# Group 0's value projection moved behind the first half of its guard scores, and ScalarE's query copy ahead of its value spread

## The chip, the cores and the metric

The kernel runs on one NeuronCore of a Trainium2 chip. The number that counts is the device time of one execution in microseconds (us). The profile is one execution of the same program, recorded by the hardware profiler; its times count from the start of its span.

The engines have short names in it: PE is TensorE's matrix multiplication and PEld its weight loads, DVE is VectorE, ACT is ScalarE, POOL is GpSimd and SP is SyncE, which only starts transfers here.

## The reference

One layer of gated cross attention with a mixture-of-experts block behind it, on 128 sequences of 64 tokens with 128 channels, in fp32:

```python
x = x + tanh(g_xattn[0]) * xattn(layernorm(x), ctx_1024, Wq, bq, Wkv, bkv, Wo, bo)
x = x + tanh(g_ffn[0])   * ffn(layernorm(x), gate_W, gate_b, wi_W, wi_b, wo_W, wo_b, lora_A, lora_B)

# xattn: 16 heads of 8 channels
q = (query @ Wq + bq);  k, v = split(context @ Wkv + bkv)
out = softmax(q k^T * 8**-0.5) v @ Wo + bo
# ffn: top-1 of 8 experts by gate logits; each expert is the shared base plus its own rank-4 LoRA
inter = relu(x @ wi_W^T + wi_b + lora_of_the_chosen_expert(x));  out = inter @ wo_W^T + wo_b
```

## The kernel before

The 128 sequences are worked in 16 **groups** of 8 (512 tokens: 4 pairs of sequences with 64 tokens each). A group passes through the stages below, and several groups are in flight at a time, one stage apart.

For the attention of a group: its rows are normalised (`ln1_all` on VectorE, `rstd1_of` on GpSimd, `ln1_apply` on ScalarE). Rows and context are transposed on TensorE (`transpose_x`, `transpose_c`) and copied out of PSUM by ScalarE (`copy_xnT`, `copy_cT`). Three projections follow on TensorE: `project_k`, `project_v`, `project_q`. ScalarE evacuates them: `k_bias` writes the keys, `v_spread` the values (two instructions of 64 partitions), `q_half` an fp16 copy of the queries, and four `q_by_head` the queries masked by head.

**Guard scores** come ahead of the real scores: `guard_scores` forms approximate scores from the fp16 queries and fp16 keys (`k_by_head` on VectorE masks them), in two halves, and VectorE's `maxima` takes the row maxima of each half. Both halves use the same PSUM tile `s_ps`, so the second half waits for the maxima of the first. `guard_transpose` turns the maxima, `copy_mT` copies them, and `scores` subtracts them in PSUM by a matmul (L1167) before it adds the real scores (L1174). `exps` (ScalarE), `products` (TensorE), `invert_sums` and `normalise` (VectorE) and `project_o` close the attention; the feed-forward block follows two groups later.

**What sets the order.** Nothing is scheduled by a program: each engine has its own hand-written list of steps in three parts, `head()`, `body(d)` for d = 3 to 14, and `tail()`. An engine runs its list in the order written, and semaphores tie the engines together. On TensorE the last argument of a step names further semaphores that must be reached, usually that the PSUM bank's last reader is done. `keep_busy(ps, n)` issues n multiplications of the identity by itself into a bank whose contents nobody needs; they compute nothing that is used. In the trace an fp32 product shows as two instructions (x2 for one 512-wide projection, x32 for the 16 products of `project_v`, x16 for eight of `keep_busy`), a transpose as one per block (x4).

The change touches the start of `head()` alone. The steps of group 0 that matter there, with their lines in the trace: `project_v` L1129, `project_k` L1118, `transpose_x` L1093, `transpose_c` L1101, `project_q` L1110, `guard_scores` L1143, `keep_busy` L1310 on TensorE; `k_bias` L528, `copy_xnT` L500, `v_spread` L538, `q_half` L513, `copy_cT` L507, `q_by_head` L519, `ln1_apply` L482, `gate_tanhs` L588 and L589, `copy_mT` L546 on ScalarE. Three waits of later steps of TensorE's list tie them together:

```python
transpose_x(group(1), bank[2], [(q16_ready, qm_ready, group(0))])   # after group 0's last q_by_head
turn_gate(bank[3], [(vb_ready, group(1))])                          # after group 1's v_spread
scores(group(0), 0, [(max_ready[1], group(0))])                     # after turn_gate, and copy_mT
```

`turn_gate` (L1296, L1297) transposes the gate's weights and turns the value bias into a part of the output bias.

Of the kernel before, what the change touches and what calls it, by code (L numbers as in the profile page):

```python
# [56 lines left out]
def group(n):  # L57

    return Group(n) if 0 <= n < NG else None
# [10 lines left out]
def reach(engine, sem, count):  # L70

    if count > 0:
        engine.wait_ge(sem, count)
# [6 lines left out]
def build(nc, x, ctx_in, g_xattn, g_ffn, Wq, bq, Wkv, bkv, Wo, bo, gate_W, gate_b, wi_W, wi_b, wo_W, wo_b,  # L80
          lora_A, lora_B, row_masks, wo_rows, rank, out):
    with ExitStack() as ctx:
# [3 lines left out]
        def sem(name):  # L86
            return ctx.enter_context(nc.semaphore(name))
# [91 lines left out]
        bank = [ctx.enter_context(nc.psum_tensor(f"bank{n}", [P, 512], F32)) for n in range(4)]  # L179
# [43 lines left out]
        cT_copied = sem("cT_copied")  # L223
# [7 lines left out]
        vb_ready = sem("vb_ready")  # L231
# [241 lines left out]
        def _(act):  # L473
# [22 lines left out]
            @of_group  # L496
            def copy_xnT(i, ps):
                act.wait_ge(xnT_done, i.n + 1)
                reach(act, q_done, i.n)
                act.activation(xnT[:, :], ps[:, :], ACT.Copy).then_inc(xnT_copied, 1)  # L500

            @of_group
            def copy_cT(i, ps):
                act.wait_ge(cT_done, i.n + 1)
                reach(act, k_done, i.n)
                reach(act, v_done, i.n)
                act.activation(cT[:, :], ps[:, :], ACT.Copy).then_inc(cT_copied, 1)  # L507

            @of_group
            def q_half(i, ps):  # L510
                act.wait_ge(q_done, i.n + 1)
                reach(act, g_done, 2 * i.n)
                act.activation(q16[:, :], ps[:, :], ACT.Identity, bias=bqc).then_inc(q16_ready, 1)  # L513
# [16 lines left out]
            @of_group  # L530
            def v_spread(i, ps):
                if i.n == 0:
                    act.wait_ge(vb_zeros, 2)
                act.wait_ge(v_done, i.n + 1)
                reach(act, pv_done[1], i.n - 1)
                for h in range(2):
                    rows = slice(64 * h, 64 * h + 64)
                    last = act.activation(vb[rows, i.parity, :, 0:2 * J:3, h * D:(h + 1) * D],  # L538
                                          ps[rows, :].rearrange("k (e j d) -> k e j d", j=J, d=D), ACT.Copy)
                last.then_inc(vb_ready, 1)  # L540
# [35 lines left out]
            def copy_biases(ps):  # L576
                act.wait_ge(bias_done, 1)
                act.activation(biasc[:, :], ps[:, 0:3 + NF], ACT.Copy).then_inc(bias_ready, 1)

            def mask_q_bias():  # L580
                act.wait_ge(bias_ready, 1)
                act.wait_ge(bias_loaded, ALL_BIAS)
                act.activation(bqm[:, :], headm, ACT.Copy, scale=bqc).then_inc(bqm_ready, 1)
                act.wait_ge(bqm_ready, 1)
# [24 lines left out]
            def head():  # L609
                copy_cT(group(0), bank[3])  # L610
                copy_biases(bank[1])
                mask_q_bias()
                ln1_apply(group(0))
                k_bias(group(0), bank[1])
                copy_xnT(group(0), bank[2])
                v_spread(group(0), bank[3])
                q_half(group(0), bank[2])
                copy_cT(group(1), bank[1])
                q_by_head(group(0), 0, bank[2])
                q_by_head(group(0), 3, bank[2])  # L620
                ln1_apply(group(1))
                q_by_head(group(0), 2, bank[2])
                q_by_head(group(0), 1, bank[2], True)
                gate_tanhs()
                v_spread(group(1), bank[3])
                copy_mT(group(0), bank[0])
                k_bias(group(1), bank[1])
                exps(group(0), 0)
                copy_xnT(group(1), bank[2])
                exps(group(0), 1)  # L630
                q_by_head(group(1), 3, bank[2])
                exps(group(0), 2)
                copy_cT(group(2), bank[0])
                q_half(group(1), bank[2])
                exps(group(0), 3)
                ln1_apply(group(2))
                q_by_head(group(1), 2, bank[2])
                k_bias(group(2), bank[1])
                q_by_head(group(1), 1, bank[2])
                q_by_head(group(1), 0, bank[2], True)  # L640
                copy_xnT(group(2), bank[3])
                v_spread(group(2), bank[1])
                copy_mT(group(1), bank[2])
                scale_wo()
                q_half(group(2), bank[3])
                exps(group(1), 0)
                copy_cT(group(3), bank[1])
                take_wo(bank[0])
                exps(group(1), 1)
                q_by_head(group(2), 2, bank[3])  # L650
                q_by_head(group(2), 0, bank[3])
                take_lora_high(bank[0])
                ln2_apply(group(0))
                exps(group(1), 2)
                copy_x2nT(group(0), bank[0])
                take_wi(bank[1])
                exps(group(1), 3)
                q_by_head(group(2), 1, bank[3])
                q_by_head(group(2), 3, bank[3], True)
                k_bias(group(3), bank[1])  # L660
                ln1_apply(group(3))
                copy_mT(group(2), bank[1])
                v_spread(group(3), bank[0])
                exps(group(2), 0)
                copy_cT(group(4), bank[1])
                copy_xnT(group(3), bank[0])
                exps(group(2), 1)
                copy_laT(group(0), bank[1])
                q_half(group(3), bank[0])
                exps(group(2), 2)  # L670
                relu(group(0), 2, bank[1])
                relu(group(0), 3, bank[3])
                exps(group(2), 3)
                k_bias(group(4), bank[1])
                ln2_apply(group(1))
                relu(group(0), 0, bank[3])
                relu(group(0), 1, bank[2])
                q_by_head(group(3), 1, bank[0])
                copy_x2nT(group(1), bank[3])
                q_by_head(group(3), 2, bank[0])  # L680
                q_by_head(group(3), 3, bank[0])
                q_by_head(group(3), 0, bank[0], True)
                ln1_apply(group(4))
                v_spread(group(4), bank[1])
                copy_mT(group(3), bank[3])
                copy_xnT(group(4), bank[3])
                copy_laT(group(1), bank[1])
                exps(group(3), 0)
                relu(group(1), 0, bank[3])
                relu(group(1), 3, bank[1])  # L690
                relu(group(1), 2, bank[2])
                exps(group(3), 1)
                relu(group(1), 1, bank[3])
# [29 lines left out]
            def tail():  # L723
# [15 lines left out]
                relu(group(15), 1, bank[1])  # L739

            head()
            for d in range(FIRST_BODY, LAST_BODY + 1):
                body(d)
# [335 lines left out]
        def _(pe):  # L1079
# [40 lines left out]
            @of_group  # L1120
            def project_v(i, ps, users):
                if i.n == 0:
                    pe.wait_ge(wkv_loaded, 16)
                pe.wait_ge(cT_copied, i.n + 1)
                evacuated(users)
                wv = wkv[:, C:2 * C].rearrange("c (a h d) -> c h a d", h=2, d=D)
                for e in range(2 * NP):
                    for h in range(2):
                        last = pe.matmul(ps[64 * h:64 * h + 64, e * S:(e + 1) * S], cT[:, e * S:(e + 1) * S],  # L1129
                                         wv[:, h], start=True, stop=True)  # L1130
                last.then_inc(v_done, 1)
# [174 lines left out]
            def keep_busy(ps, times, users=()):  # L1306

                evacuated(users)
                for _ in range(times):
                    pe.matmul(ps[:, 0:P], ident[:, :], ident[:, :], start=True, stop=True)  # L1310
# [3 lines left out]
            def head():  # L1314
# [1 line left out]
                transpose_c(group(0), bank[3], ())  # L1316
                keep_busy(bank[1], 2)
                turn_biases(bank[1], ())
                keep_busy(bank[3], 2, [(cT_copied, group(0))])
                project_v(group(0), bank[3], [(cT_copied, group(0))])  # L1320
                project_k(group(0), bank[1], [(bias_ready, group(0))])
                transpose_x(group(0), bank[2], ())
                transpose_c(group(1), bank[1], [(kT_ready, group(0))])
                project_q(group(0), bank[2], [(xnT_copied, group(0))])
                guard_scores(group(0), 0, ())
                keep_busy(bank[3], 8, [(vb_ready, group(0))])
                guard_scores(group(0), 1, [(max_ready[0], group(0))])
                project_v(group(1), bank[3], [(vb_ready, group(0))])
                project_k(group(1), bank[1], [(cT_copied, group(1))])
# [209 lines left out]
```

## Time and profile before

| | |
|---|---|
| median of 3 runs | 395.03 us |
| lowest and highest | 392.41 and 395.7 us |
| the profiled execution's own time | 394.62 us |
| its span | 392.8 us |
| PE busy | 375.5 us, 96% of the span |
| ACT busy | 288.9 us, 74% |
| DVE busy | 278.9 us, 71% |
| chain that ended last | PE 91%, DVE 3%, ACT 2% |

The span runs from the first to the last instruction; the profiled execution's own time is 1.82 us longer. A busy share over the whole span mixes the start, where the engines still wait for each other, with the long middle, so the rows further down are taken by stretch.

### The profile page before, as it was taken

To read this page: it belongs to the slowest core of one execution; us is meant where nothing else is said; L and a number is where in the kernel's file an instruction comes from. 1 tells how busy PE (TensorE), PEld (TensorE's weight loads), DVE (VectorE), ACT (ScalarE), POOL (GpSimd) and SP (SyncE) were. 2 spreads that over 40 slices of the span, in tenths; PEclk is the share of its full clock that TensorE was granted. 3 is DMA by queue.
4 is the path that set the end of the run, shared out by engine and by line. 5 is a ranking of instruction groups with operands and counts; after the bars stand their busy time and mean duration, and the time that the engine had idled before them with its cause. 6 is when DMAs were issued, how large, how long until landed. Compare 5 with 4: busy or idle time off the path is not lost.

```text
span 392.8 us, 17658 instructions
## 1 busy us (share of the span) xinstructions
PE 375.5 (96%) x7666; PEld 257.3 (66%) x7666; DVE 278.9 (71%) x672; ACT 288.9 (74%) x537; POOL 85.2 (22%) x108
## 2 busy tenths in 40 slices
PE   7878899999999999999999999999999999989886
PEld 6555575858576676857667585857667585746664
DVE  6568977877767776776777678677767867674830
ACT  4787998787787878688787778878878886847242
POOL 4111312050222222031222203122221302211111
PEclk9999999999999999999999999999999999999999
DMA  6511100020111101010110201111100100000001
GB/s 174 92 55 32 55 12 23 3 82 4 55 30 58 29 31 57 2 57 28 58 31 29 57 3 55 32 55 30 41 19 13 47 3 29 3 28 6 28 2 53
DMA packets 31787, 14.74 MB, mean 38 GB/s; under 512 B 5807, under 2 KB 31582, under 8 KB 31710
## 3 DMA queue, kind: packets, MB, share of 16 engines
q1 hardware_dynamic: 31264, 13.40, 12.0%
q8 instruction: 61, 1.00, 1.0%
q10 hardware_dynamic: 446, 0.20, 0.2%
q14 instruction: 16, 0.13, 0.1%
HBM read 9.41 MB, written 4.19 MB: 35 GB/s over the span
## 4 chain that ended last, share of the span: by engine, by line
PE 91%; DVE 3%; ACT 2%; issue 2%; DMA 1%; POOL 0%; SPq 0%; DVEq 0%; ACTq 0%; POOLq 0%
PE bank L1265 16%; PE bank L1246 14%; PE bank L1190 8%; PE s_ps L1174 8%; PE bank L1195 7%; PE bank L1129 4%; PE bank L1207 4%; PE s_ps L1167 4%; PE bank L1118 4%; PE bank L1110 4%; PE bank L1253 3%; PE s_ps L1143 3%; PE bank L1227 2%; PE bank L1216 2%; PE bank L1093 2%; PE bank L1101 2%
## 5 line engine op out<-in xcount | busy, mean ns | idle before, releaser
L800 DVE TENSOR_REDUCE mx<-s_ps 128x32 bf16<-128x2048 f32 x32 | 73.5, 2298 | 28.0 <-PE s_ps L1143 27.9
L554 ACT ACTIVATE pf<-s_ps 128x512 f32<-128x512 f32 x128 | 69.4, 595 | 21.8 <-PE s_ps L1174 21.2
L807 DVE RECIPROCAL linv<-bank 128x256 f32<-128x256 f32 x32 | 56.1, 1753 | 21.5 <-PE bank L1195 21.5
L1246 PE MATMUL bank<-x2nT,wit 128*128 128x512 f32 x128 | 68.6, 619 | 1.4 <-ACT hid L574 0.9
L1265 PE MATMUL bank<-wot,hid 128*128 128x128 f32 x504 | 66.4, 281 | 0.9 <-ACT hid L574 0.9
L1265 PEld LDWEIGHTS bank<-wot,hid 128*128 128x128 f32 x504 | 59.7, 191 | 5.2 <-issue 4.5
L405 POOL TENSOR_TENSOR rstd<-var,half_power 128x4 f32<-128x4 f32 x32 | 33.8, 1057 | 127.7 <-DVE var L769 127.7
L434 POOL TENSOR_TENSOR x1b<-x,wobs 128x512 f32<-128x512 f32 x16 | 20.4, 1278 | 156.3 <-DVE ot L887 156.3
L574 ACT ACTIVATE hid<-bank,biasc 128x512 f32<-128x512 f32 x64 | 43.7, 686 | 13.8 <-PE bank L1253 13.6
L519 ACT ACTIVATE qm<-bank,bqm,masks 128x512 f32<-128x512 f32 x64 | 47.9, 784 | 0.0
L1174 PE MATMUL s_ps<-qm,kT 32*64 32x128 f32 x2048 | 42.3, 270 | 0.0
L1190 PE MATMUL bank<-pf,vb 128*32 128x64 f32 x2048 | 35.5, 221 | 0.6 <-issue 0.6
L1190 PEld LDWEIGHTS bank<-pf,vb 128*32 128x32 f32 x2048 | 30.2, 110 | 7.2 <-issue 6.8
L1174 PEld LDWEIGHTS s_ps<-qm,kT 32*64 32x64 f32 x2048 | 33.6, 131 | 0.0
L1195 PE MATMUL bank<-pf,ones 128*32 128x256 f32 x512 | 33.6, 379 | 0.0
L1167 PEld LDWEIGHTS s_ps<-mT,pick 32*64 32x64 bf16 x512 | 8.0, 101 | 34.7 <-issue 18.7
L538 ACT ACTIVATE vb<-bank 64x512 f32<-64x512 f32 x32 | 18.9, 592 | 15.5 <-PE bank L1129 15.3
L793 DVE TENSOR_SCALAR km<-kT,masks 128x512 f16<-128x512 f32 x64 | 27.8, 498 | 2.9 <-ACT kT L528 2.9
L823 DVE TENSOR_TENSOR x<-bank,xb 128x512 f32<-128x512 f32 x16 | 11.1, 691 | 23.6 <-PE bank L1207 23.6
L1246 PEld LDWEIGHTS bank<-x2nT,wit 128*128 128x128 f32 x128 | 20.7, 189 | 9.9 <-issue 6.2
L482 ACT ACTIVATE x2n<-x,shift,rstd 128x128 f32<-128x128 f32 x64 | 26.2, 485 | 0.4 <-POOL shift L407 0.4
L482 ACT ACTIVATE xn<-xt,shift,rstd 128x128 f32<-128x128 f32 x64 | 26.4, 498 | 0.0
(106 smaller groups left out, 546.3 us busy)
## 6 DMA issues: line engine op xcount, KB each, us to landing
xt<-in_x SPq DMA_DIRECT2D x16, 256.0 KB, 2.8
ct<-in_ctx SPq DMA_DIRECT2D x16, 256.0 KB, 2.8
out<-ot SPq DMA_DIRECT2D x15, 256.0 KB, 2.3
wirows<-in_L_ffn_wi_W SPq DMA_DIRECT2D x1, 256.0 KB
worows<-in_L_ffn_wo_W SPq DMA_DIRECT2D x1, 256.0 KB
out<-ot SPq DMA_DIRECT2D x1, 192.0 KB, 2.1
wkv<-in_L_xattn_Wkv ACTq DMA_DIRECT2D x1, 128.0 KB, 2.8
wq<-in_L_xattn_Wq ACTq DMA_DIRECT2D x1, 64.0 KB, 5.4
```

The costliest lines, as they stand in the source:

```text
L405: pool.tensor_tensor(to[:, :], var[:, :], half_power[:, :], ALU.pow).then_inc(done, 1)
L482: last = act.activation(to[:, p, :], src[:, p, :], ACT.Identity, bias=shift[:, p:p + 1], scale=rstd[:, p:p + 1])
L519: last = act.activation(qm[:, i.parity, j, :], ps[:, :], ACT.Identity, bias=bqm[:, j:j + 1], scale=headm[:, j:j + 1])
L554: act.activation(pf[:, p, :, b].rearrange("k g j q -> k g (j q)"), s_ps[:, :, b * J * S:(b + 1) * J * S], ACT.Exp, scale=SCALE).then_inc(( ...
L574: act.activation(hid[:, f, :], ps[:, :], ACT.Relu, bias=wibc[:, f:f + 1]).then_inc(relu_done[f], 1)
L800: dve.tensor_reduce(mx[:, :, :].rearrange("q j (g r) -> q g r j", g=GH)[:, :, 2 * m:2 * m + 2, :], s_ps[:, :, :].rearrange("q g (r j k) -> ...
L807: dve.reciprocal(linv[:, 2 * m:2 * m + 2, :].rearrange("c p t -> c (p t)"), ps[:, 2 * P:4 * P]).then_inc(linv_ready[m], 1)
L1174: last = pe.matmul(s_ps[64 * h:64 * h + 64, g, b * J * S:(b + 1) * J * S], kT[rows, i.parity, cols], qm[rows, i.parity, h::2, cols], start ...
L1190: pe.matmul(ps[32 * g:32 * g + 32, (2 * r + b) * S:(2 * r + b + 1) * S], vb[:, i.parity, (2 * p + b) * GH + g, 2 * j:2 * j + 2, :].rearran ...
L1195: last = pe.matmul(ps[32 * g:32 * g + 32, 2 * P:4 * P], ones[:, 2 * j:2 * j + 2, :].rearrange("k a d -> k (a d)"), pf[:, 2 * m:2 * m + 2, ...
L1246: pe.matmul(ps[:, :], wit[:, f * P:(f + 1) * P], x2nT[:, :], start=True, stop=False, skip_group_check=True)
L1265: last = pe.matmul(ps[:, p * P:(p + 1) * P], hid[:, f, p * P:(p + 1) * P], wot[:, f, :], start=(f == 0), stop=(f == NF - 1))
```

## The change

In TensorE's `head()` group 0's `project_v` leaves its place ahead of `project_k` and goes behind the first half of group 0's guard scores. The two `keep_busy` multiplications ahead of it stay, but write another bank and lose their wait. The eight `keep_busy` multiplications between the two halves of the guard scores become three, in another bank, without the wait for `vb_ready`. In ScalarE's `head()` group 0's `q_half` and `v_spread` change places. All other lists stay as they are; no transfer is added or moved.

```diff
@@ ScalarE, head() @@
                 copy_xnT(group(0), bank[2])
+                q_half(group(0), bank[2])
                 v_spread(group(0), bank[3])
-                q_half(group(0), bank[2])
                 copy_cT(group(1), bank[1])
@@ TensorE, head() @@
                 turn_biases(bank[1], ())
-                keep_busy(bank[3], 2, [(cT_copied, group(0))])
-                project_v(group(0), bank[3], [(cT_copied, group(0))])
+                keep_busy(bank[0], 2)
                 project_k(group(0), bank[1], [(bias_ready, group(0))])
                 transpose_x(group(0), bank[2], ())
                 transpose_c(group(1), bank[1], [(kT_ready, group(0))])
                 project_q(group(0), bank[2], [(xnT_copied, group(0))])
                 guard_scores(group(0), 0, ())
-                keep_busy(bank[3], 8, [(vb_ready, group(0))])
+                project_v(group(0), bank[3], [(cT_copied, group(0))])
+                keep_busy(bank[0], 3)
                 guard_scores(group(0), 1, [(max_ready[0], group(0))])
```

TensorE's list from the bias transpose to the second half of the guard scores, before. In these rows `ident` is the identity, `wkv` the weights of keys and values, `cT` and `xn` the context and the rows, `km,q` the fp16 keys and queries.

```order
L1275 MATMUL bank<-ident,biasrows 128x7
L1310 MATMUL bank<-ident 128x128 x2
L1129 MATMUL bank<-wkv,cT 64x64 x16
L1118 MATMUL bank<-cT,wkv 128x512
L1093 MATMUL bank<-ident,xn 128x128 x4
L1101 MATMUL bank<-ident,ct 128x128 x4
L1110 MATMUL bank<-xnT,wq 128x512
L1143 MATMUL s_ps<-km,q 64x256 x16
L1310 MATMUL bank<-ident 128x128 x8
L1143 MATMUL s_ps<-km,q 64x256 x16
```

The same stretch of TensorE's list now:

```order
L1275 MATMUL bank<-ident,biasrows 128x7
L1310 MATMUL bank<-ident 128x128 x2
L1118 MATMUL bank<-cT,wkv 128x512
L1093 MATMUL bank<-ident,xn 128x128 x4
L1101 MATMUL bank<-ident,ct 128x128 x4
L1110 MATMUL bank<-xnT,wq 128x512
L1143 MATMUL s_ps<-km,q 64x256 x16
L1129 MATMUL bank<-wkv,cT 64x64 x16
L1310 MATMUL bank<-ident 128x128 x3
L1143 MATMUL s_ps<-km,q 64x256 x16
```

The 16 products of `project_v` (L1129) moved down by five steps, past the key projection, both transposes, the query projection and the first guard scores, and the filler (L1310) behind them shrank from 8 to 3.

ScalarE's list from the key copy to group 1's value spread, as a difference (`vb` is the spread values, `q` the fp16 queries, `qm` the queries masked by head, `xn` the normalised rows):

```order
 L528 ACTIVATE kT<-bank,biasc 128x512
 L500 ACTIVATE xnT<-bank 128x512
-L538 ACTIVATE vb<-bank 64x32x2x8 x2
-L513 ACTIVATE q<-bank,biasc 128x512
+L513 ACTIVATE q<-bank,biasc 128x512
+L538 ACTIVATE vb<-bank 64x32x2x8 x2
 L507 ACTIVATE cT<-bank 128x512
 L519 ACTIVATE qm<-bank,bqm,masks 128x512 x2
```

On ScalarE the query copy went ahead of the value spread; the two instructions of the spread now stand directly ahead of group 1's context copy and everything behind it.

## Rows read from the trace of the kernel before

**Rows 1.** Busy time by stretch: from:to, length, busy per engine, granted clock, DMA share, GB/s.

```profile
0.00:10.00 10.00, 7.50 (x55) 6.73 (x55) 6.01 (x29) 4.00 (x8) 4.60 (x15) 1.00 0.62 178
10.00:14.00 4.00, 3.57 (x18) 1.85 (x14) 1.35 (x4) 2.05 (x4) 1.09 (x2) 1.00 0.66 69
24.00:44.00 20.00, 16.40 (x474) 11.11 (x474) 15.97 (x35) 16.69 (x32) 2.55 (x4) 1.00 0.20 57
60.00:100.00 40.00, 40.00 (x850) 27.44 (x849) 30.23 (x80) 31.55 (x60) 8.85 (x12) 1.00 0.09 26
```

**Rows 2.** The chain that ended last, 8 to 23 us: start, length, what.

```profile
8.32 1.91 PE bank L1129 x32
...
18.43 2.31 DVE mx L800
```

**Rows 3.** PE in order of time: start, length, instructions, idle time before and its releaser.

```profile
5.00 1.11 PE L1101 MATMUL bank<-ident,ct 128*128 128x128 f32 x4 [0.17 <-DMA ct<-in_ctx]
7.10 1.22 PE L1310 MATMUL bank<-ident 128*128 128x128 f32 x4
10.16 1.22 PE L1118 MATMUL bank<-cT,wkv 128*128 128x512 f32 x1
11.17 0.72 PE L1118 MATMUL bank<-cT,wkv 128*128 128x512 f32 x1
11.73 0.60 PE L1093 MATMUL bank<-ident,xn 128*128 128x128 f32 x4
13.23 1.08 PE L1110 MATMUL bank<-xnT,wq 128*128 128x512 f32 x2
15.09 0.42 PE L1143 MATMUL s_ps<-km,q 32*64 32x256 f16 x16 [0.78 <-ACT q L513]
15.44 2.05 PE L1310 MATMUL bank<-ident 128*128 128x128 f32 x16
17.93 0.42 PE L1143 MATMUL s_ps<-km,q 32*64 32x256 f16 x16 [0.44 <-DVE mx L800]
18.29 1.15 PE L1129 MATMUL bank<-wkv,cT 128*64 128x64 f32 x32
19.37 1.12 PE L1118 MATMUL bank<-cT,wkv 128*128 128x512 f32 x2
21.63 0.25 PE L1296 MATMUL bank<-ident,gaterows 40*128 40x40 f32 x1
22.23 0.32 PE L1167 MATMUL s_ps<-mT,pick 32*64 32x256 bf16 x8
24.25 0.32 PE L1167 MATMUL s_ps<-mT,pick 32*64 32x256 bf16 x8 [1.23 <-ACT pf L554]
```

**Rows 4.** ACT in order of time, 6 to 23 us, same columns.

```profile
6.15 0.60 ACT L507 ACTIVATE cT<-bank 128x512 f32<-128x512 f32 x1 [1.41 <-PE bank L1101]
11.93 0.69 ACT L528 ACTIVATE kT<-bank,biasc 128x512 f32<-128x512 f32 x1 [2.54 <-PE bank L1118]
12.52 0.59 ACT L500 ACTIVATE xnT<-bank 128x512 f32<-128x512 f32 x1
13.00 1.19 ACT L538 ACTIVATE vb<-bank 64x512 f32<-64x512 f32 x2
14.35 0.69 ACT L513 ACTIVATE q<-bank,biasc 128x512 f16<-128x512 f32 x1 [0.16 <-PE bank L1110]
14.93 0.59 ACT L507 ACTIVATE cT<-bank 128x512 f32<-128x512 f32 x1
18.27 1.45 ACT L519 ACTIVATE qm<-bank,bqm,masks 128x512 f32<-128x512 f32 x2
19.78 1.20 ACT L538 ACTIVATE vb<-bank 64x512 f32<-64x512 f32 x2
21.30 0.60 ACT L546 ACTIVATE mT<-bank 128x512 bf16<-128x512 bf16 x1 [0.32 <-PE bank L1153]
21.79 0.68 ACT L528 ACTIVATE kT<-bank,biasc 128x512 f32<-128x512 f32 x1
```

## Prediction

> **What bounds the kernel now.** I read the busy time by stretch first [rows 1]: from 60 us on TensorE has no idle time at all (40.00 of 40 us; the long middle reads the same), before that it has some (16.40 of 20 us between 24 and 44 us). So the long middle is bound by TensorE, and this change touches nothing in it. What the start does matters in one way only: when TensorE gets to group 0's first scores (L1167), which stand at 22.23 us [rows 3]. After these both kernels have the same lists, so a later or earlier start of them moves the end by as much, less what later waits give back.
>
> The second view is the chain that ended last [rows 2]. It shows group 0's value projection on the path (8.32 us, 1.91 us long) and later the maxima of the guard scores (2.31 us for each half, the second half's shown). The third is TensorE and ScalarE in order of time [rows 3, 4]. The reader is to see two rates in it. The two instructions of the key projection start 1.01 us apart (10.16, 11.17), the transposes follow 0.56 us later (11.73): the rate doubled at about 11.17 us. Four context transposes took 1.11 us at 5.00, four of the rows 0.60 us at 11.73. The granted clock reads 1.00 in both stretches [rows 1], so it doesn't show this; by the pitch the first is the 1.2 GHz level, the second the 2.4 GHz one. Before it rose TensorE had been busy for 7.50 of the first 10 us.
>
> And the reader is to see that ScalarE hardly idles from 11.93 to 20.98 us: 0.16 us before the query copy, then steps that overlap by 0.1 us until group 1's value spread ends (19.78 + 1.20) [rows 4].
>
> **The change, step by step.** *The gain.* The key projection takes the value projection's slot at 8.3 us, at the low rate: two pitches of 1.01, so 10.3 us, result out at about 10.5 (its first instruction took 1.22 us from its start [rows 3]). Keys copied 10.5 to 11.2 (0.69) [rows 4]. The row transposes run 10.3 to 11.4 (1.11 at the low rate; 10.9 if it rises earlier), their copy 11.4 to 12.0 (0.59). The query projection starts 0.12 us behind that copy, as before (13.11 to 13.23): 12.1 to 13.2 (1.08). The query copy, now first in ScalarE's list, 13.25 to 13.95 (0.69). The first guard scores then start at 14.0 instead of 15.09: **1.1 us earlier** (0.6 to 1.6, with the transposes all at one rate or the other). VectorE's key masks need the keys of 11.2 and are not late. The maxima of the first half run 14.5 to 16.8 (2.31). In their shade TensorE does the value projection: it begins 0.36 us behind the guard scores, as group 1's did (17.93 to 18.29), 14.35 to 15.5 (1.15 at the high rate). Three filler products take 3/8 of 2.05 = 0.77, to 16.3, so nothing holds the second half: 16.85, maxima 17.35 to 19.65 instead of 20.74. On VectorE's side everything is 1.1 us early.
>
> *What it costs.* On ScalarE the value spread now waits for that later projection: idle from 13.95 to 15.5 us, 1.55 us, then the spread 15.5 to 16.7 (1.19). Queued behind it are group 1's context copy, two masked query copies, group 1's normalised rows, two more masked query copies, the two tanhs and group 1's value spread. Of these the context copy and the query copies had their input long before (the context transposes by 12, the queries by 13.2). The context copy started at 14.93 before and starts at 16.6 now (0.1 overlap): **1.67 us later**. The row of steps from there to the end of group 1's spread is unbroken, 14.93 to 20.98 = 6.05 us [rows 4], so it ends at 22.65.
>
> *Where the two meet.* TensorE's guard transpose comes at 19.8 us, early, but the row transposes of group 1 behind it wait for group 0's last masked queries: 18.27 + 1.45 = 19.72 before [rows 4], 21.4 now. The gate transpose (L1296) then waits for group 1's value spread: 20.98 before, 22.65 now. Before, that transpose came at 21.63 [rows 3], so ScalarE had 21.63 - 20.98 = 0.65 us to spare there. It now loses 1.67, so 1.67 - 0.65 = **1.0 us late** on TensorE: gate transpose at 22.7, scores 0.60 us behind it (21.63 to 22.23) at 23.3. ScalarE's copy of the maxima (0.60) ends at 23.2 and adds nothing. The 1.1 us won on VectorE's side are lost idle: TensorE waits there from 20.2 to 21.5 and again from 22.1 to 22.7. If the rate rises earlier or later than 11.17, both kernels shift together; with every step at the high rate the same working gives 1.2, so the term is 0.8 to 1.3.
>
> *What costs nothing.* The filler ahead of the keys loses a wait that was already met (the context copy ended at 6.75 [rows 4], the filler began at 7.10 [rows 3]) and fills the same time. Five filler products fewer is 5/8 of 2.05 = 1.28 us of work that only bridged TensorE's wait for the maxima; the value projection now bridges it. No transfer is moved. GpSimd's output-bias sum and SyncE's reload of the rows hang on the gate transpose and go with it, 1.0 us later.
>
> *What comes after.* From the scores on, the exponentials wait for scores and the next scores for exponentials (1.23 us at 24.25 [rows 3]); these waits are between steps that are all moved by the same time, so they don't shrink. I find no wait on anything that stays behind, and let the 1.0 us through to 60 us, where TensorE is full and nothing is given back. The bound from below is all given back, 0.
>
> The sum is +1.0 us on the profiled execution, 394.62 to 395.6. That execution stands 0.4 under the median of 395.03, so the forecast is **396.0 us**, 0.3% up. Its own runs lie 392.41 to 395.7 apart; about 1% is what a measurement here can tell from no change, so I call it no change with a lean to slower.
>
> *A rule beside a row.* ScalarE waited 0.32 us for the guard transpose before copying the maxima (21.30), while group 1's keys, done at 19.37 + 1.12 = 20.49 [rows 3], stood next in its list and were copied only at 21.79 [rows 4]: it did not run ahead. The Trainium skill (TensorE: Matmul & The Clock Gate, section "Architectural detail: the array is 16× 32×32, not 1× 128×128") says that "ACT/DVE are strict FIFO", which speaks against this change. By that rule the sum is the one above; were ScalarE to run ahead, the context copy (0.59) and a masked query copy (about 0.73) would fill most of the 1.55 us, and the sum would be that of the first rival.
>
> **The rivals.** *A: the gain survives.* If the value spread doesn't hold ScalarE back, because the value projection starts before the guard scores finish or the 0.65 us to spare are really 1.5 or more, the scores follow VectorE's side, 1.1 us early: 395.03 - 1.1 = 393.9. Against it: the order on both engines is fixed, and the durations have rows.
>
> *B: TensorE's clock falls in the new holes.* Place: 20.2 to 21.5, 22.1 to 22.7, and the wait for the first exponentials behind them, three pauses with some 2 us of work between them. Price: at the lower level work takes double, so half of the low stretch is lost. The only such stretch that the trace shows ends at 11.17 and holds 7.50 + 1.17 = 8.7 us of work [rows 1, 3], so up to 4.3; the least is one value projection, 1.91 against 19.37 - 18.29 = 1.08, so 0.8. I take 4.3, by the row that is a whole stretch: 395.03 + 1.0 + 4.3 = 400.3, slower by 1.3%. It decides from a loss of 2.95 us on, 5.9 us at the low level. Against it: the wait of 1.23 us at 24.25 left the pitch high.
> The Trainium skill (the same page, "What's actually happening") says that "the default state is throttled, and activity releases the throttle"; no row here shows how much of a pause it takes.
>
> *C: the clock rises late.* The work ahead of the rise is now a key projection and transposes instead of values and keys. If it rises only behind the value projection, the query projection costs 0.97 more (1.01 against 1.08 / 2 per instruction, twice) and starts 0.4 later, the guard scores 0.4 (their 0.42 doubled), the values 0.8: 2.6 in all, 398.6, up by 0.9%.
>
> *D: all given back* before 60 us, by a wait that I missed: 395.0.
>
> *That the change doesn't do what it says* is excluded: the lists show it.
>
> **How the numbers follow.** Forecast 0.62, D 0.13, A 0.10, C 0.09, B 0.06. The range takes in A, D and the forecast (0.85) with about a microsecond of what medians of three differ by, from below 393.9 and above to half of C: 393.4 to 398.0. Faster by over 1% (under 391.1): none of the cases, 0.02 for what runs can do. Slower by over 1% (above 399.0): B and a little of C, 0.07. Within 1%: 0.91.
>
> **What would show it.** Of the steps: the first guard scores near 14.0 us; ScalarE idle about 1.5 us before group 0's value spread, with the value projection as releaser; the second maxima over near 19.7; TensorE idle about 1.3 us before group 1's row transposes, and the gate transpose behind group 1's value spread; the first scores near 23.3; the pieces from there as before. Wrong would be: scores at 21.2 (A), slow pitches behind 22 us (B) or at the query projection (C), or scores at 23.3 and the same time at 60 us as before (D).

## The result and the profile after

The changed kernel took 396.48 us (median of 20 executions, 395.45 to 398.6) against 393.85 us before (392.18 to 395.99): a ratio of 1.006 with an interval of 1.0044 to 1.0076. It is slower by 0.6%, some 2.4 us by the ratio (1.7 to 3.0); the medians are 2.6 us apart. The forecast was +1.0 us; the time lies in its range, but the mechanism that I priced covers less than half of the loss.

ScalarE's wait came as worked out, and so did the pauses that it makes on TensorE; the gain ahead of them did not. ScalarE after the change, in order of time (start, length, instructions, idle time before and its releaser), answers to [rows 4]:

```profile
11.69 0.69 ACT L513 ACTIVATE q<-bank,biasc 128x512 f16<-128x512 f32 x1 [1.23 <-PE bank L1110]
14.04 1.19 ACT L538 ACTIVATE vb<-bank 64x512 f32<-64x512 f32 x2 [1.67 <-PE bank L1129]
15.26 0.60 ACT L507 ACTIVATE cT<-bank 128x512 f32<-128x512 f32 x1
...
20.12 1.19 ACT L538 ACTIVATE vb<-bank 64x512 f32<-64x512 f32 x2
21.34 0.60 ACT L546 ACTIVATE mT<-bank 128x512 bf16<-128x512 bf16 x1
```

ScalarE waits 1.67 us for the value projection (I had 1.55) and then works without a pause until group 1's value spread ends at 21.31. TensorE after the change, same columns, answers to [rows 3]:

```profile
7.37 1.02 PE L1118 MATMUL bank<-cT,wkv 128*128 128x512 f32 x2
9.16 0.66 PE L1093 MATMUL bank<-ident,xn 128*128 128x128 f32 x4 [0.77 <-ACT xn L482]
...
12.43 0.42 PE L1143 MATMUL s_ps<-km,q 32*64 32x256 f16 x16 [0.78 <-ACT q L513]
12.78 1.15 PE L1129 MATMUL bank<-wkv,cT 128*64 128x64 f32 x32
...
20.19 0.63 PE L1093 MATMUL bank<-ident,xn 128*128 128x128 f32 x4 [1.59 <-ACT qm L519]
21.46 0.23 PE L1296 MATMUL bank<-ident,gaterows 40*128 40x40 f32 x1 [0.64 <-ACT vb L538]
...
22.04 0.32 PE L1167 MATMUL s_ps<-mT,pick 32*64 32x256 bf16 x8
...
24.05 0.44 PE L1167 MATMUL s_ps<-mT,pick 32*64 32x256 bf16 x8 [1.23 <-ACT pf L554]
24.27 1.08 PE L1174 MATMUL s_ps<-qm,kT 32*64 32x128 f32 x32
25.28 2.08 PE L1110 MATMUL bank<-xnT,wq 128*128 128x512 f32 x2
...
29.36 1.54 PE L1190 MATMUL bank<-pf,vb 128*32 128x64 f32 x64
30.72 1.04 PE L1195 MATMUL bank<-pf,ones 128*32 128x256 f32 x16
...
37.12 0.42 PE L1143 MATMUL s_ps<-km,q 32*64 32x256 f16 x16
```

The reader is to see the two pauses that I expected (1.59 us for group 0's last masked queries, 0.64 us for group 1's value spread), and behind the third one, at 24.05, what I had given a small chance: the query projection of group 1 takes 2.08 us, where group 0's took 1.08 in [rows 3]. The stretches of the changed kernel (from:to, length, busy per engine, granted clock, DMA share, GB/s) say why:

```profile
22.00:23.00 1.00, 0.83 (x41) 0.55 (x40) 0.86 (x4) 0.60 (x2) 0.43 (x1) 1.00 0.00 0
23.00:24.00 1.00, 0.00 (x0) 0.00 (x0) 1.00 (x1) 1.00 (x3) 0.92 (x1) 0.75 0.00 0
24.00:25.00 1.00, 0.95 (x40) 0.89 (x40) 1.00 (x4) 0.49 (x2) 0.00 (x0) 0.50 0.00 0
...
30.00:31.00 1.00, 1.00 (x58) 0.90 (x52) 0.00 (x0) 1.00 (x3) 1.00 (x1) 0.83 0.42 125
31.00:32.00 1.00, 1.00 (x40) 0.49 (x37) 0.16 (x1) 0.71 (x2) 0.22 (x1) 1.00 0.06 16
...
24.00:44.00 20.00, 18.52 (x458) 12.32 (x458) 14.13 (x26) 14.87 (x29) 2.45 (x3) 0.84 0.19 56
```

TensorE's granted clock falls from 1.00 to 0.50 (2.4 to 1.2 GHz) between 23 and 24 us and is back only between 30 and 31; from 24 to 44 us it averages 0.84, where [rows 1] have 1.00. From the first scores to group 1's second guard scores (L1143) it takes 37.12 - 22.04 = 15.08 us. All 20 executions of the changed kernel have a mean clock of 0.987 or 0.991.

The first scores stand at 22.04 us, no later than the 22.23 of [rows 3]. That comparison misleads, as the second trace of the kernel before shows (e4, below): it depends on when TensorE's rate rises at the start.

### The profile page after: what moved, and what is told of

It is laid out like the page before. It is cut to its first block, busy times and chain, and to the rows that moved or that the text cites. A ratio compares the mean times of both kernels' runs of the same rounds, so it can differ in the third digit from the quotient of the medians.

```text
span 394.4 us, 17638 instructions
## 1 busy us (share of the span) xinstructions
PE 375.1 (95%) x7656; PEld 255.7 (65%) x7656; DVE 278.8 (71%) x672; ACT 289.0 (73%) x537; POOL 85.3 (22%) x108
## 4 chain that ended last, share of the span: by engine, by line
PE 90%; ACT 4%; DVE 2%; issue 2%; DMA 1%; POOL 0%; SPq 0%; DVEq 0%; ACTq 0%; POOLq 0%
PE bank L1265 16%; PE bank L1246 14%; PE bank L1190 8%; PE s_ps L1174 8%; PE bank L1195 7%; PE bank L1207 4%; PE s_ps L1167 4%; PE bank L1129 4%; PE bank L1110 4%; PE bank L1253 3%; PE bank L1118 3%; PE s_ps L1143 3%; PE bank L1227 2%; PE bank L1216 2%; PE bank L1093 2%; PE bank L1101 2%
## 5 line engine op out<-in xcount | busy, mean ns | idle before, releaser
L1174 PE MATMUL s_ps<-qm,kT 32*64 32x128 f32 x2048 | 43.2, 275 | 0.0
L1195 PE MATMUL bank<-pf,ones 128*32 128x256 f32 x512 | 33.5, 379 | 0.0
```

Source lines behind the costliest of these rows:

```text
L1174: last = pe.matmul(s_ps[64 * h:64 * h + 64, g, b * J * S:(b + 1) * J * S], kT[rows, i.parity, cols], qm[rows, i.parity, h::2, cols], start ...
L1195: last = pe.matmul(ps[32 * g:32 * g + 32, 2 * P:4 * P], ones[:, 2 * j:2 * j + 2, :].rearrange("k a d -> k (a d)"), pf[:, 2 * m:2 * m + 2, ...
```

## The experiments

Ratios are to the kernel before on the same chip, with their 95% intervals. Clock is the mean granted clock of the profiled execution.

| run | median us | before us | ratio | clock |
|---|---|---|---|---|
| changed kernel | 396.48 | 393.85 | 1.006 (1.0044 to 1.0076) | 0.991 |
| e1 all three pauses filled | 393.73 | 393.51 | 0.9994 (0.9978 to 1.001) | 1.0 |
| e2 masked queries first | 393.75 | 393.51 | 1.0002 (0.9982 to 1.0023) | 1.0 |
| e3 ScalarE's swap alone | 394.51 | 393.51 | 1.0034 (1.001 to 1.0059) | 1.0 |
| e4 kernel before, one execution | 393.16 | 393.51 | | 1.0 |
| e5 last pause filled | 394.87 | 393.35 | 1.0048 (1.0026 to 1.0069) | 0.996 |
| e6 first two pauses filled | 395.89 | 393.35 | 1.0048 (1.0028 to 1.0068) | 1.0 |
| e7 keys first alone | 393.39 | 393.35 | 1.0015 (0.9994 to 1.0036) | 0.999 |
| e8 changed kernel again | 396.97 | 393.35 | 1.0094 (1.007 to 1.0117) | 0.991 |
| e9 before, with fillers | 392.89 | 393.53 | 0.9984 (0.9959 to 1.0008) | 1.0 |
| e10 e2 with fillers | 393.29 | 393.53 | 0.9984 (0.9963 to 1.0005) | 1.0 |
| e11 before, fewer fillers | 392.83 | 393.53 | 0.9998 (0.9973 to 1.0023) | 1.0 |

**e1, all three pauses filled.** The products are of the identity by itself, into PSUM that nobody needs then.

```diff
 guard_transpose(group(0), bank[0], ())
+keep_busy(s_ps[:, 0, :], 5)
 transpose_x(group(1), bank[2], [(q16_ready, qm_ready, group(0))])
+keep_busy(s_ps[:, 0, :], 2)
 turn_gate(bank[3], [(vb_ready, group(1))])
 scores(group(0), 0, [(max_ready[1], group(0))])
+keep_busy(bank[0], 4)
```

> The changed kernel with filler products in the three pauses that TensorE has since the change: 5 behind group 0's guard transpose, 2 behind group 1's row transposes, 4 behind group 0's first scores; nothing else differs. Two terms (ScalarE's wait costs 1 to 2 us at the first scores, and the fallen clock costs about 2 us behind them): the granted clock stays at 1.00 between 24 and 44 us, the first scores stay where the changed kernel has them, and the time falls by about 2 us but stays above that of the kernel before: ratio 1.000 to 1.004. Clock alone (the change costs nothing but the fall): ratio 0.998 to 1.001. ScalarE's wait alone (the fall is there but hidden by other waits): ratio stays 1.006.

The clock stayed (0.999 or 1.000 in all 12 executions) and the time came back by the whole loss. The first scores hardly moved (22.25 against 22.04), and from there group 1's second guard scores come 34.52 - 22.25 = 12.27 us later. The rows of e1 from TensorE in order of time:

```profile
20.41 0.63 PE L1093 MATMUL bank<-ident,xn 128*128 128x128 f32 x4 [0.42 <-ACT qm L519]
...
22.25 0.32 PE L1167 MATMUL s_ps<-mT,pick 32*64 32x256 bf16 x8
...
24.99 1.12 PE L1110 MATMUL bank<-xnT,wq 128*128 128x512 f32 x2
...
27.20 1.10 PE L1190 MATMUL bank<-pf,vb 128*32 128x64 f32 x64
28.12 1.05 PE L1195 MATMUL bank<-pf,ones 128*32 128x256 f32 x16
...
34.52 0.42 PE L1143 MATMUL s_ps<-km,q 32*64 32x256 f16 x16
```

The query projection is back at 1.12 us. So the fall is shown to be a cause. By the ratio alone "clock alone" could hold too; the first scores of e3 and e4, and e6, speak against it.

**e2, masked queries first.** In ScalarE's list, from the changed kernel:

```diff
 q_half(group(0), bank[2])
+q_by_head(group(0), 0, bank[2])
+q_by_head(group(0), 3, bank[2])
 v_spread(group(0), bank[3])
 copy_cT(group(1), bank[1])
-q_by_head(group(0), 0, bank[2])
-q_by_head(group(0), 3, bank[2])
```

> The changed kernel with two of group 0's masked query copies ahead of its value spread in ScalarE's list, so that ScalarE has work while the value projection runs; TensorE's list is that of the changed kernel. Two terms: ScalarE's idle time before the value spread falls from 1.67 to about 0.2 us, group 1's value spread ends 1.4 us earlier, the first scores come 1.4 us earlier, TensorE's pause before them shrinks, and the time falls by 1.4 us if the clock still falls (ratio 1.001 to 1.004) and by 3 us or more if it doesn't (ratio 0.996 to 1.000). Clock alone: the first scores move, but the time follows the granted clock only: 1.006 with a fall, 1.000 without.

ScalarE's wait shrank from 1.67 to 0.33 us, as the first of these rows of e2 shows, and TensorE's pause for the masked queries from 1.59 to 0.26:

```profile
15.06 1.20 ACT L538 ACTIVATE vb<-bank 64x512 f32<-64x512 f32 x2 [0.33 <-PE bank L1129]
```

```profile
19.89 0.63 PE L1093 MATMUL bank<-ident,xn 128*128 128x128 f32 x4 [0.26 <-ACT qm L519]
...
21.73 0.32 PE L1167 MATMUL s_ps<-mT,pick 32*64 32x256 bf16 x8
```

In this trace TensorE's rate rises as late as in the first trace of before. Against e6, where it does too and the first scores come at 23.23, they are 1.5 us earlier here, about what I expected.

The clock kept 1.00 in 6 of 12 executions and fell less far in the mean (0.991 to 0.996) in the others; the two at 0.991 took 395.28 and 395.31 us, the rest 392.93 to 394.62. One exchange on ScalarE undoes most of the loss.

**e3, ScalarE's swap alone,** in the kernel before:

```diff
-v_spread(group(0), bank[3])
 q_half(group(0), bank[2])
+v_spread(group(0), bank[3])
```

> The kernel before with one part of the change alone: in ScalarE's list group 0's query copy goes ahead of its value spread; TensorE's list is that of before. Two terms: ScalarE waits about 1.2 us for the query projection, and its row of steps is late by that, less the 0.65 us to spare: first scores 0.5 us later, no fall of the clock, since TensorE's pauses stay short: ratio 1.000 to 1.003. Clock alone: 1.000 unless the granted clock falls.

```profile
12.33 0.69 ACT L513 ACTIVATE q<-bank,biasc 128x512 f16<-128x512 f32 x1 [1.23 <-PE bank L1110]
12.91 1.18 ACT L538 ACTIVATE vb<-bank 64x512 f32<-64x512 f32 x2
```

ScalarE stands idle for 1.23 us ahead of the query copy, where the kernel before spread the values and idled 0.16 [rows 4]. The ratio is 1.0034, 1.3 us, just above what I expected. In its trace, where TensorE's rate rises early as in e4 (below), the first scores stand at 20.90, 0.88 us behind those of e4, of which its guard scores (13.07 against 12.87) already had 0.2. The traced execution kept its clock, but against what I expected 5 of the 10 had a mean of 0.996. Their median is 396.29 us, that of the five at 1.00 is 393.65, so most of the loss here lies in executions with a fall, and the ratio is no clean measure of ScalarE's lateness.

**e4, the kernel before again.**

> The kernel before once more, for a second trace of its start: whether TensorE's rate rises at 11.17 us in every execution or as early as in the changed kernel's trace (near 7 us). Two terms: the granted clock reads 1.00 from 14 us on, and the first scores come between 20 and 22.3 us, by when the rate rises. Phase (the two traces differ by when the rate rises and by nothing else): the first scores at 22.2 us again.

Its TensorE rows in order of time:

```profile
7.48 1.15 PE L1129 MATMUL bank<-wkv,cT 128*64 128x64 f32 x32
...
12.87 0.42 PE L1143 MATMUL s_ps<-km,q 32*64 32x256 f16 x16 [0.78 <-ACT q L513]
...
20.02 0.32 PE L1167 MATMUL s_ps<-mT,pick 32*64 32x256 bf16 x8
...
33.13 0.42 PE L1143 MATMUL s_ps<-km,q 32*64 32x256 f16 x16
```

On ScalarE, group 1's context copy:

```profile
12.72 0.59 ACT L507 ACTIVATE cT<-bank 128x512 f32<-128x512 f32 x1
```

The value projection takes 1.15 us here, the 1.91 of [rows 2] there: the rate had already risen by 7.5 us, not at 11.17. I call the two an early and a late rise. The first scores come at 20.02 instead of 22.23. So the trace that I predicted from was one of a late rise. The changed kernel's trace has an early one too (its key projection took 1.02 us at 7.37), and against e4 its first scores are 22.04 - 20.02 = **2.0 us late**, with the guard scores only 12.87 - 12.43 = 0.44 early. From the first scores to group 1's second guard scores e4 takes 13.11 us; the changed kernel's 15.08 is **2.0 us more**. Both terms are visible here side by side. The sum of 4.0 stands unchanged at 64 us (the same guard scores at 64.42 in e4 and 68.41 in the changed kernel); 3.0 of it is left at the ends of the spans (391.4 and 394.4), as e4 alone has a stop of 0.6 us without a releaser later on, in its projections (L1129); where the rest goes stays open. Against the first trace of before the changed kernel is 37.12 - 35.35 = 1.8 us behind, and its span 1.6 longer. How many executions of the kernel before rise early was not measured; the 2.6 us between the medians lie between the two.

**e5 and e6, one part of the fillers each:** e5 keeps only the 4 behind the first scores, e6 only the 5 and 2 ahead of them.

> The changed kernel with 4 filler products behind group 0's first scores only, in the pause that the kernel before has there as well (1.23 us); the two pauses ahead of the scores stay. If the sum of the pauses lets the clock fall: granted clock 1.00 or a shorter fall, ratio 1.000 to 1.004. If the two pauses ahead of the scores alone let it fall: granted clock falls as in the changed kernel, ratio 1.004 to 1.008. No part of ScalarE's wait is touched, so the first scores stay at about 22 us in both.

> The changed kernel with filler products in the two pauses ahead of the first scores only (5 and 2); the pause behind the scores stays as in the kernel before. If the new pauses are what lets the clock fall (the two terms): granted clock 1.00 between 24 and 44 us, ratio 0.998 to 1.003, like the run with all three filled. If the fall hangs on the pause behind the scores: it falls as in the changed kernel, ratio 1.004 to 1.008.

First a row of e5, then rows of e6, each by stretch:

```profile
22.00:24.00 2.00, 2.00 (x43) 1.45 (x44) 1.41 (x4) 0.85 (x3) 0.98 (x1) 0.50 0.00 0
```

```profile
22.00:24.00 2.00, 1.80 (x48) 1.25 (x46) 0.66 (x4) 1.69 (x3) 0.23 (x1) 1.00 0.00 0
24.00:26.00 2.00, 0.78 (x43) 0.58 (x41) 2.00 (x3) 1.58 (x3) 1.11 (x1) 1.00 0.00 0
```

With the pauses ahead of the scores left open (e5) the clock falls in 6 of 7 executions (means 0.991 to 0.996), in the traced one from 22 us. With those filled (e6) it stays at 1.00 in all 6, though the pause behind the scores is as long as ever (1.23 us). So it takes the new pauses to let it fall. The pause behind the scores adds to it: with it filled, 4 of the 7 executions of e5 have a mean of 0.996 or 1.00, where the changed kernel has 0.987 or 0.991, and e10, below, is e2 with it filled and had no fall in 12 executions, against 6 of 12.

e6 also looks at ScalarE's term with no clock in it: 1.0048, 1.9 us (1.1 to 2.7), from six executions of which two took 394.3 to 394.6 us and four 395.9 to 396.2. Its traced execution had a late rise, like the first trace of before, and the first scores at 23.23 against 22.23: +1.0, what I worked out for that case.

```profile
13.62 0.42 PE L1143 MATMUL s_ps<-km,q 32*64 32x256 f16 x16 [0.78 <-ACT q L513]
...
23.23 0.32 PE L1167 MATMUL s_ps<-mT,pick 32*64 32x256 bf16 x8
```

Against that stands e1 with 0.9994, all of its 12 executions between 393.3 and 394.2 us. By its early rise its first scores were 22.25 - 20.02 = 2.2 us late, but a stop of TensorE inside group 0's first products was missing. It takes 0.60 us, with no releaser, in both traces of before (here e4) and 0.36 in e6:

```profile
26.61 0.26 PE L1190 MATMUL bank<-pf,vb 128*32 128x64 f32 x4 [0.60 <-issue]
```

From the first scores to group 1's second guard scores e4 takes 13.11 us, e6 12.92 and e1 12.27. That e1 came back further than e6 is not settled by these runs, and so what ScalarE's lateness alone costs on the whole time stays open; that it delays the first scores, by 1.0 or 2.0 us, the traces show.

**e7, keys first alone,** in the kernel before:

```diff
-project_v(group(0), bank[3], [(cT_copied, group(0))])
 project_k(group(0), bank[1], [(bias_ready, group(0))])
+project_v(group(0), bank[3], [(cT_copied, group(0))])
```

> The kernel before with one part of the change alone: group 0's key projection ahead of its value projection, the values right behind it and ahead of the row transposes, all else as before (ScalarE's order too). If the gain at the front is real: keys copied a value projection earlier, first guard scores 0.1 to 0.4 us earlier, no wait on ScalarE, clock 1.00, ratio 0.997 to 1.001. If the key projection's place costs anything by itself: first scores later and ratio over 1.002.

```profile
14.75 0.42 PE L1143 MATMUL s_ps<-km,q 32*64 32x256 f16 x16 [0.78 <-ACT q L513]
...
21.90 0.32 PE L1167 MATMUL s_ps<-mT,pick 32*64 32x256 bf16 x8
```

Both at a late rise, its guard scores came 0.34 us earlier than those of [rows 3] and its first scores 0.33 earlier; the ratio is not distinct from 1. The key projection's place shows no cost and brings next to nothing.

**e8, the changed kernel again.**

> The changed kernel once more, for a second trace of its fall and its start beside the runs above on the same chip. Two terms: a fall of the granted clock to 0.50 that begins between 23 and 25 us, first scores at 22 to 23.5 us, ratio 1.005 to 1.008. Chance (the fall of the first trace was one of a few): clock 1.00 in the trace and a ratio near 1.003.

The fall is there in all 4 executions (0.987 to 0.991); the ratio is 1.0094. It is no chance of one execution. In the trace it begins earlier than I expected, between 20 and 22 us, so ahead of the first scores (22.53) and of the pause behind them:

```profile
20.00:22.00 2.00, 1.05 (x6) 0.79 (x7) 0.29 (x1) 1.96 (x7) 0.00 (x0) 0.86 0.00 0
22.00:24.00 2.00, 1.82 (x42) 1.20 (x42) 1.36 (x4) 0.68 (x3) 0.93 (x1) 0.50 0.00 0
```

**e9, e10, e11.** e9 adds the 4 fillers behind the first scores to the kernel before; e10 adds them to e2; e11 has 3 fillers instead of 8 in the kernel before:

```diff
-keep_busy(bank[3], 8, [(vb_ready, group(0))])
+keep_busy(bank[3], 3, [(vb_ready, group(0))])
```

> The kernel before with the 4 filler products behind group 0's first scores and nothing else: no clock to save there and no step of the change. If the run with all three pauses filled came back to the time before only because those four fillers also remove a stop of TensorE of 0.6 to 0.8 us inside group 0's first products (seen before, missing in both runs that had them): the stop is gone here too, third to fourth scores 2.6 us apart instead of 3.5, ratio 0.997 to 0.999. If the fillers matter through the clock alone: the stop stays and ratio 0.999 to 1.002.

> The changed kernel with two masked query copies ahead of the value spread in ScalarE's list, and the 4 fillers behind the first scores. Two terms and the stop: ScalarE's wait nearly gone, the clock at 1.00 or a shorter fall, the stop gone: ratio 0.996 to 1.000, the best of the variants of the change. If the clock falls all the same: 0.999 to 1.004.

> The kernel before with 3 instead of 8 filler products between the halves of group 0's guard scores, as the change has them, all else as before: TensorE then pauses 1.7 us there. If fewer fillers are what lets the clock fall: granted clock falls between 15 and 25 us, ratio 1.004 or more. If the fall comes from ScalarE's lateness (the pauses ahead of the first scores): clock 1.00, first scores unmoved, ratio 0.998 to 1.002.

In e9 the stop inside the products stayed. The rows of e9 from TensorE in order of time:

```profile
20.49 1.16 PE L1310 MATMUL bank<-ident 128*128 128x128 f32 x8
...
26.36 0.37 PE L1190 MATMUL bank<-pf,vb 128*32 128x64 f32 x12 [0.72 <-issue]
```

So the fillers behind the scores don't remove it; what governs that stop stays open. It is there in e10 too (0.58 us), where I expected it gone. e10 kept its clock in all 12 executions and took 393.29 us. Neither e9 nor e10 is distinct from the kernel before (both 0.9984, intervals that reach over 1), so no version here is shown to beat it. In e11 the traced execution kept its clock with a pause of 1.56 us between the guard scores, and its first scores stood at 20.04; 4 of its 10 executions had a mean of 0.996, against 3 of the 80 of the kernel before that ran beside the experiments. But e9, which has more fillers and not fewer, had 4 of 12, so it is not shown that fewer fillers make a fall more frequent. The falls of e11 are shorter than the changed kernel's, and its median doesn't show them (0.9998).

## Why the prediction was right or wrong

**The gain** at the first guard scores hangs on the rise of the rate, and there my working failed. I worked it out as 1.1 us from a trace with a late rise; at a late rise it is 15.09 - 13.62 = 1.5 us ([rows 3] and e6, whose list is the changed kernel's up to there), inside my bounds, and at an early one 0.44 us (12.87 to 12.43), below them. The reason is in a row of after: the row transposes wait 0.77 us for the normalised rows, so the key projection's early slot is lost time. My working put them directly behind the key projection, and its claim that both kernels shift together whenever the rate rises is wrong: the kernel before gains from an early rise, the changed one less.

**What it costs** on ScalarE was right: idle for 1.67 us, worked out as 1.55; the row of steps behind it unbroken, 15.26 to 21.31 = 6.05 us, just as before.

**Where the two meet** was right as a mechanism: pauses of 1.59 and 0.64 us ahead of the first scores, with the releasers that I named. In size, the +1.0 holds at a late rise (e6 against [rows 3]); at an early one it is 2.0 (the changed kernel against e4), outside my bounds of 0.8 to 1.3. It is the same failed step: at an early rise group 1's context copy starts at 15.26 against e4's 12.72, 2.5 us later and not 1.67, and 0.65 of that was to spare.

**What comes after** failed. That a delay goes through unchanged held (the lag on e4 is the same at 37 and at 64 us). But I put the fall of the clock aside as rival B with a chance of 0.06, and it happened in every execution of the changed kernel. Place and form were as B says; its price was 2.0 us against e4 (15.08 and 13.11) and not 4.3. By itself the fall cost more: the stop inside the first products, which e4 has, is missing in the changed kernel, whose products run through from 29.36 to 31.69, and in e1, which kept its clock, so the fall cost 15.08 - 12.27 = 2.8 us. It stayed under 4.3 for two reasons that the rows show: the low stretch was 7 us long, and in it TensorE also waited for exponentials, so not all of it was work. What I had against B, that the pitch stayed high after the wait of 1.23 us at 24.25, was read from a single pause that the kernel before has as well; here two new ones stand close ahead of it. The Trainium skill's sentence beside B (TensorE: Matmul & The Clock Gate, section "What's actually happening"), that activity releases the throttle, agrees with these rows: 0.50 behind the pauses in the changed kernel, 1.00 with two of them filled (e6).

**The rule beside a row** held: ScalarE did not run ahead of its waiting value spread (1.67 us idle), as strict order has it. My sentence on what it could have run missed a wait, though: group 1's context copy also waits for group 0's value projection, since `copy_cT` overwrites what that projection reads. The masked queries behind it could fill the time, and e2, which puts them there by hand, took the wait down to 0.33 us.

**The rivals.** A did not come: against e4 nothing of the gain survived at the first scores. C did not come; its own rows give 2 x (1.01 - 0.54) = 0.94 for the query projection, not 0.97, and nothing hangs on that. D did not come either, as the lag at 64 us shows. The likeliest case alone would give 394.9 on the median of 393.85, 1.6 us under the 396.48 measured; the fall adds 2.0 to 2.8, and the delay is 1.0 or 2.0 by the rise. So the sum failed by a term that I had listed and not added. That the 396.0 came within 0.5 us was luck: it stood on a median of three executions that was 1.2 us above the later one of 20, and this made up for most of the missing term.

## What to carry to other kernels

Before moving work to an engine's later slot, follow what is queued behind its consumer: here 1.67 us of waiting on ScalarE, with 0.65 us to spare, undid a gain of 0.4 to 1.5 us. Then look at the pauses that the delay makes on TensorE: a delay of 1 to 2 us cost another 2 to 3 through the clock, and filler products in the two new pauses were enough to keep it. And take a second trace of the kernel before when its start shows a change of rate: the two here differ by 2.2 us at the first scores, and a sum worked out from the one did not hold for the other.

## What the runs showed of the hardware that I had not expected

The same program shows TensorE's rate rising near 6 us in one execution (fillers of 0.61 us at 5.98 in e4) and at 11.17 us in another; the kernel before ran 392 to 396 us over its executions. The granted clock reads 1.00 in the first stretches [rows 1] although the pitch there is that of the lower level, while the later fall does show (0.50). And TensorE stops for 0.32 to 0.72 us inside group 0's first products, between products that have nothing to wait for, with no releaser in the trace: in both traces of before, e3, e6, e7, e9 and e10. Both traces of the changed kernel, e1 and e5 have no such stop; in e2 and e11 the sums behind the products (L1195) take 1.74 and 1.80 us instead of 1.05.
